# Modulation columns by matrix products and experts with stationary weights in an adaLN transformer block on eight cores

## The edit

Two parts. First, the sa and ca columns come from eight small matmuls on TensorE (`front_columns`), one VectorE operation adds 0 or 1 to them (`keep_front`), and VectorE alone scales and shifts the transposed tokens, in four pieces of 256 columns; six of the matmuls on idle data at the start are left out. Second, groups 2 to 7 hold the weights stationary in blocks of 128 and stream both tiles at once (256 tokens). The result is already turned, so the product needs no transposes. The routing weights must then lie along the columns: ScalarE repeats each of them 32 times (`widen`), TensorE transposes that, twice per group (`spread`), and VectorE multiplies silu by it (`weigh_silu`). The expert columns of a group are interleaved on the host so that each block of 128 has 32 columns of each expert. The three blocks of a group form two spans, of two blocks and of one.

```diff
+SPANS = [(0, 2), (2, GK)]
-WARM_FIRST, WARM_HALF, WARM_TURN, WARM_NORM = 14, 10, 6, (0, 2, 0)
+WARM_FIRST, WARM_HALF, WARM_TURN, WARM_NORM = 14, 4, 6, (0, 2, 0)
 # TensorE
+            def front_columns(b):
+                pe.wait_ge(ld_mod[b], 16)
+                for q in range(2):
+                    for c in range(C):
+                        last = nc.tensor.matmul(front_of(b)[:, q:q + 1], wfront_sb[:, b, c, q, :], c_silu[:, c, 0:1],
+                                                start=(c == 0), stop=(c == C - 1))
+                last.then_inc(front_done, 1)
             turn_h(0)
             keep_warm(WARM_HALF, BK_Y)
+            pe.wait_ge(silu_c, 2)
+            for b in range(C):
+                front_columns(b)
             turn_h(1)
...
-            for s in range(2, STEPS + 3):
-                if 2 < s < STEPS:
-                    gate_up(s, 0)
-                    gate_up(s, 1)
-                if s < STEPS + 2:
-                    turn_hv(s - 2)
-                if s > 2:
-                    down(s - 3)
+            turn_hv(0)
+            gate_up(3, 0)
+            gate_up(3, 1)
+            turn_hv(1)
+            down(0)
+            def blocks_of(g, k, n, dst):
+                a, b = SPANS[n]
+                for q in range(a, b):
+                    rows = slice(q * P, (q + 1) * P)
+                    for c in range(C):
+                        last = mm3(dst[:, q - a, :], gu_hi[g % ERING][:, c, k, rows], gu_lo[g % ERING][:, c, k, rows],
+                                   h2_hi[:, c, :], h2_lo[:, c, :], c == 0, c == C - 1, shared=True)
+                return last
+            def up_turned(g):
+                for n in range(len(SPANS)):
+                    if g == FIRST:
+                        pe.wait_ge(hv_done, OLD - 1 + n)
+                    else:
+                        pe.wait_ge(hTlo_done, spans_of(g - 2) + n + 1)
+                    blocks_of(g, 1, n, upT(n)).then_inc(upT_done, 1)
+            def spread(g):
+                pe.wait_ge(widened, g - FIRST + 1)
...
+                for t in range(QT):
+                    last = nc.tensor.transpose(spread_of(g)[:, t * P:(t + 1) * P], w_wide[:, g % 2, t, :], id_f[:, :])
+                last.then_inc(spread_done, 1)
+            gate_turned(FIRST)
+            turn_hv(2)
+            down(1)
+            up_turned(FIRST)
+            turn_hv(3)
+            down(2)
+            spread(FIRST)
+            gate_turned(FIRST + 1)
+            down(3)
+            spread(FIRST + 1)
+            up_turned(FIRST + 1)
+            for g in range(FIRST + 2, GROUPS):
+                down_turned(g - 2)
+                spread(g)
+                gate_turned(g)
+                up_turned(g)
+            for g in range(GROUPS - 2, GROUPS):
+                down_turned(g)
 # ScalarE
-            act.wait_ge(cols_ready, 2)
-            act.wait_ge(h_turned, 2)
-            shift_scale(h_f[:, 0], PS[:, BK_H[0], :], 0, 0).then_inc(h_act, 1)
-            act.wait_ge(h_act, 1)
+            act.wait_ge(h_dve, 2)
             copy(h_hi[:, 0], h_f[:, 0]).then_inc(hhi_done, 1)
...
+            for g in range(FIRST, GROUPS):
+                for n in range(len(SPANS)):
+                    silu_turned(g, n)
+                if g == FIRST:
+                    hv_high(2)
+                    widen(g)
+                if g + 1 < GROUPS:
+                    widen(g + 1)
+                if g + 2 < GROUPS:
+                    split_gu(g + 2, 0)
+                if g == FIRST:
+                    hv_high(3)
+                    split_gu(g + 2, 1)
+                for n in range(len(SPANS)):
+                    high_turned(g, n)
+                if FIRST < g < GROUPS - 2:
+                    split_gu(g + 2, 1)
+                if g + 1 < GROUPS:
+                    split_d(g + 1)
 # VectorE
+            def shifted_tokens(half, c):
+                dve.wait_ge(h_turned, half + 1)
+                nc.vector.tensor_scalar(h_f[:, c, half * 2 * P:(half + 1) * 2 * P], turned_half(half, c),
+                                        mod[:, C + c:C + c + 1], mod[:, c:c + 1], ALU.mult, ALU.add).then_inc(h_dve, 1)
             moments(0)
             norm(0)
             moments(1)
-            dve.wait_ge(silu_c, 1)
-            dve.wait_ge(ld_mod[0], 16)
-            mod_columns(0, 0)
             norm(1)
-            dve.wait_ge(ld_mod[1], 16)
-            mod_columns(0, 1)
-            shifted_tokens()
+            keep_front()
+            for c in range(C):
+                for half in range(2):
+                    shifted_tokens(half, c)
...
+            def weigh_silu(g, n):
+                a, b = SPANS[n]
+                dve.wait_ge(spread_done, g - FIRST + 1)
+                dve.wait_ge(silT_done, spans_of(g - 1) + n + 1)
+                nc.vector.tensor_tensor(silT[:, a:b, :], spread_of(g).unsqueeze(1).to_broadcast([P, b - a, Q]),
+                                        silT[:, a:b, :], ALU.mult).then_inc(silT_weighed, 1)
+            for g in range(FIRST, GROUPS):
+                for n in range(len(SPANS)):
+                    weigh_silu(g, n)
+                for n in range(len(SPANS)):
+                    times_up_turned(g, n)
+                for n in range(len(SPANS)):
+                    low_turned(g, n)
```

More of the change, by code:

```diff
@@ L37 @@
 SIL = 5
+FIRST = 2
+OLD = FIRST * QT
+SHARE = P // GE
+SPANS = [(0, 2), (2, GK)]
 HELD = 4
@@ L59 @@
 BK_T = [5, 4]
-BK_H = [2, 4]
+BK_H = [[2, 4], [3, 5]]
+BK_FRONT = 6
 BK_ROWS = 0
@@ L66, with build @@
 BK_OUT = [7, 6]
-def build(nc, x, xo, c_rows, wcols, wcols2, wrows, rwT, rope, ident, maskf, wfirst, wqk, wv, wo, wgu, wd, out):
+def build(nc, x, xo, c_rows, wfront, wcols2, wrows, rwT, rope, ident, maskf, wfirst, wqk, wv, wo, wgu, wd, out):
     ctx = ExitStack()
@@ L139, in build @@
         c_silu = ab("c_silu", [P, C, P])
-        wcols_sb = ab("wcols_sb", [P, 2, 2 * C, M])
+        wfront_sb = ab("wfront_sb", [P, C, C, 2, P])
+        wcols_sb = ab("wcols_sb", [P, 2 * C, M])
+        zero_one = ab("zero_one", [P, 2])
         wrows_sb = ab("wrows_sb", [P, C, 2 * M])
@@ L151, in build @@
         rot_lo = ab("rot_lo", [P, 2, T + Q], F32R)
-        product = [[cosx[:, q * M:(q + 1) * M] for q in range(3)] + [sinx[:, 0:M]],
-                   [xn[:, q, :] for q in range(2 * C)]]
+        product = [xn[:, q, :] for q in range(2 * C)]
         negmax = ab("negmax", [P, 2, QT])
@@ L181, in build @@
         h2_lo = sb("h2_lo", [P, C, Q], F32R)
+        silT = sb("silT", [P, GK, Q])
+        w_wide = sb("w_wide", [P, 2, QT, P])
+        hT_hi = sb("hT_hi", [P, 2, GK, Q], F32R)
+        hT_lo = sb("hT_lo", [P, 2, GK, Q], F32R)
         PS = ctx.enter_context(nc.psum_tensor("PS", [P, 8, T], F32))
@@ L244, in build @@
         cols_ready = sem("cols_ready")
+        front_done = sem("front_done")
+        front_ready = sem("front_ready")
         gate_bound = sem("gate_bound")
@@ L308, in build @@
         down_done = sem("down_done")
+        gateT_done = sem("gateT_done")
+        upT_done = sem("upT_done")
+        widened = sem("widened")
+        spread_done = sem("spread_done")
+        silT_done = sem("silT_done")
+        silT_weighed = sem("silT_weighed")
+        hT_done = sem("hT_done")
+        hThi_done = sem("hThi_done")
+        hTlo_done = sem("hTlo_done")
+        downT_done = sem("downT_done")
         out_ready = sem("out_ready")
@@ L339, in steps_of, with spans_of, gateT, upT @@
             return max(n for n, (gg, _) in enumerate(ORDER) if gg <= g) + 1 if g >= 0 else 0
+        def spans_of(g):
+            return len(SPANS) * (g - FIRST + 1) if g >= FIRST else 0
+        def gateT(n):
+            a, b = SPANS[n]
+            return PS[:, BK_GATE[n], 0:(b - a) * Q].rearrange("p (k q) -> p k q", q=Q)
+        def upT(n):
+            a, b = SPANS[n]
+            return PS[:, BK_UP[n], 0:(b - a) * Q].rearrange("p (k q) -> p k q", q=Q)
+        def spread_of(g):
+            return PS[:, BK_TURN[g % 2], 0:Q]
         def up_of(s):
@@ L347, in h2_of, with turned_half, front_of @@
             return PS[:, BK_H2[t][c], P:2 * P]
+        def turned_half(half, c):
+            return PS[:, BK_H[half][c], 0:2 * P]
+        def front_of(b):
+            return PS[:, BK_FRONT, 2 * b:2 * b + 2]
         def row_of(n):
@@ L419, in _ @@
             for b in range(C):
-                sp.dma_start(wcols_sb[:, 0, 2 * b:2 * b + 2], wcols[b]).then_inc(ld_mod[b], 16)
+                sp.dma_start(wfront_sb[:, b], wfront[b]).then_inc(ld_mod[b], 16)
             load_head(0)
@@ L425, in _ @@
             load_v(1)
-            sp.dma_start(wcols_sb[:, 1], wcols2).then_inc(ld_mod2, 16)
+            sp.dma_start(wcols_sb[:, :, :], wcols2).then_inc(ld_mod2, 16)
             load_qk(1)
@@ L480, in turn_h @@
                     for c in range(C):
-                        last = nc.tensor.transpose(PS[:, BK_H[c], j * P:(j + 1) * P],
```

(162 more changed lines are left out.)

4 lines of the change are left out of this document (2 added, 2 removed).

## The program it belongs to

```python
mod = (_silu(L0_c) @ L0_wmod).reshape(4, 6, 1, -1)
sa, ca, ga, sb, cb, gb = (mod[:, i] for i in range(6))     # ga, gb: bounded away from 0
h = _layernorm(x) * (1 + ca) + sa
x = x + ga * attention(h)                                  # causal, rotary, 16 heads
h = _layernorm(x) * (1 + cb) + sb
probs = softmax(h @ router_w.T)
rw, sel = top_k(probs, 8); rw = rw / sum(rw)
for e in range(32):
    w_e = sum(where(sel == e, rw, 0), -1)
    acc += ((silu(h @ wg[e]) * (h @ wu[e])) @ wd[e]) * w_e[:, None]
x = x + gb * acc
```

## Where the time went without the edit

| | |
|---|---|
| median of 3 runs | 197.53 us (197.30 to 197.61) |
| the profiled execution's own time | 197.59 us |
| its span, slowest core | 195.6 us (cores 194.4 to 195.6) |
| TensorE busy | 187.7 us (96%) |
| VectorE, ScalarE, GpSimd busy | 133.5, 134.7, 131.6 us |
| granted TensorE clock | 1.00 (0.999 on one core) |

### One profiled run, no edit

How to read it: one execution, slowest core, us unless ns; L and a number is a source line. 1 busy time by engine, 2 the same in 40 slices (tenths; PEclk the granted TensorE clock), 3 DMA queues, 4 the chain that set the end, 5 groups by cost and what they waited for, 6 DMA issues and landing times.

```text
span 195.6 us, 3676 instructions; the slowest of 8 cores (194.4 to 195.6 us)
## 1 busy us (share of the span) xinstructions
PE 187.7 (96%) x1192; PEld 168.0 (86%) x1192; DVE 133.5 (68%) x335; ACT 134.7 (69%) x296; POOL 131.6 (67%) x92
## 2 busy tenths in 40 slices
PE   7689999999999999999999999999999999999993
PEld 2348878898998898899999999997999999999992
DVE  2578998886769768667687778866893534425544
ACT  4076697998798999788779878847776566654230
POOL 0324279899889999996696975631499996694000
PEclk9999999999999999999999999999999999999999
DMA  6999960998202006107700110000026666110001
GB/s 125 278 292 319 335 204 5 231 292 287 103 0 107 3 0 170 51 0 164 267 3 0 9 73 3 0 0 3 2 50 210 235 233 242 27 58 0 3 0 54
DMA packets 6914, 21.70 MB, mean 111 GB/s; under 512 B 880, under 2 KB 1392, under 8 KB 6896
## 3 DMA queue, kind: packets, MB, share of 16 engines
q1 hardware_dynamic: 6896, 21.47, 35.5%
HBM read 21.20 MB, written 0.26 MB: 110 GB/s over the span
## 4 chain that ended last, share of the span: by engine, by line
PE 61%; POOL 13%; issue 7%; DVE 7%; ACT 6%; DMA 4%; SPq 1%; ACTq 0%; DVEq 0%; POOLq 0%
PE PS L461 17%; PE PS L463 15%; PE PS L462 15%; POOL rot_lo L1333 5%; PE PS L589 4%; DMA raw_qk<-wfirst 4%; POOL rot_f L1360 3%; PE PS L740 3%; PE PS L575 3%; POOL v_lo L1333 2%; POOL gu_lo L1333 2%; ACT rot_hi L784 1%; ACT prob L863 1%; DVE PS L1101 1%; DVE sinx L1093 1%
## 5 line engine op out<-in xcount | busy, mean ns | idle before, releaser
L1333 POOL TENSOR_TENSOR gu_lo<-raw_gu,gu_hi 128x768 fp32r<-128x768 f32 x16 | 29.7, 1870 | 7.0 <-ACT gu_hi L784 3.8
L1333 POOL TENSOR_TENSOR rot_lo<-rot_f,rot_hi 128x768 fp32r<-128x768 f32 (+1 forms) x15 | 26.6, 1771 | 11.7 <-ACT rot_hi L784 11.7
L1286 DVE SCALAR_TENSOR_TENSOR hv<-PS,w_tok,sil 128x96 f32<-128x96 f32 x64 | 15.8, 310 | 22.9 <-PE PS L463 22.8
L1360 POOL TENSOR_TENSOR rot_f<-cosx,sinx 128x768 f32<-128x768 f32 x14 | 25.8, 1846 | 0.3 <-DVE sinx L1094 0.3
L1101 DVE CUSTOM_DVE_ANT_0 PS<-PS,mask 128x512 f32<-128x512 f32 (+1 forms) x32 | 17.5, 576 | 12.0 <-PE PS L463 11.8
L1333 POOL TENSOR_TENSOR qk_lo<-raw_qk,qk_hi 128x512 fp32r<-128x512 f32 x16 | 20.6, 1289 | 6.3 <-ACT qk_hi L784 6.3
L863 ACT ACTIVATE prob<-PS,negmax 128x256 f32<-128x256 f32 (+1 forms) x31 | 17.7, 576 | 10.4 <-DVE negmax L1101 10.3
L1090 DVE TENSOR_TENSOR cosx<-PS,rope_sb 128x768 f32<-128x768 f32 x16 | 15.3, 956 | 8.7 <-PE PS L463 8.7
L461 PE MATMUL PS<-h_hi,qk_hi 128*128 128x256 f32 (+1 forms) x62 | 21.1, 340 | 0.2 <-POOL qk_lo L1333 0.2
L463 PE MATMUL PS<-h_hi,qk_lo 128*128 128x256 f32 (+1 forms) x62 | 20.8, 336 | 0.0
L462 PE MATMUL PS<-h_lo,qk_hi 128*128 128x256 f32 (+1 forms) x62 | 20.8, 335 | 0.0
(11 more groups left out here) (164 smaller groups left out, 559.7 us busy)
## 6 DMA issues: line engine op xcount, KB each, us to landing
raw_gu<-wgu SPq DMA_DIRECT2D x8, 768.0 KB, 7.2
raw_qk<-wqk SPq DMA_DIRECT2D x7, 512.0 KB, 4.7
raw_d<-wd SPq DMA_DIRECT2D x8, 384.0 KB, 4.8
raw_v<-wv SPq DMA_DIRECT2D x4, 512.0 KB, 9.6
raw_o<-wo SPq DMA_DIRECT2D x4, 512.0 KB, 9.5
xn<-x SPq DMA_DIRECT2D x2, 256.0 KB, 4.0
wcols_sb<-wcols SPq DMA_DIRECT2D x2, 256.0 KB, 6.4
raw_qk<-wfirst SPq DMA_DIRECT2D x2, 256.0 KB, 8.8
```

The source lines that it names most:

```text
L1286: last = nc.vector.scalar_tensor_tensor(hv[:, s % HV, cols], up[:, cols], w_tok[:, t, g * GE + e:g * GE + e + 1], sil[:, s % SIL, cols], A ...
L1333: return nc.gpsimd.tensor_tensor(dst, src, hi.bitcast(F32), ALU.subtract)
L1360: nc.gpsimd.tensor_tensor(rot_f[:, :], cosx[:, :], sinx[:, :], ALU.add).then_inc(rotated, 1)
```

## On the chip

Change in run time: -1.2%.

The changed kernel is faster: the ratio of its time to that of the kernel before is 0.9877, 95% interval 0.9851 to 0.9904. It took 194.91 and 195.03 us against 197.53, which is 2.5 to 2.6 us less. In 9 of 12 runs of the changed kernel, and in 6 of 27 of the kernel before, the cores of one or both dies were granted a TensorE clock of about 0.85 and the changed kernel took 210.9 us or more, and such runs and cores are left out of every other number here.

What follows compares the result with a forecast made beforehand. The prediction took an always busy TensorE to bound the experts, and a chain through ScalarE's shift the start: 197.53 - 2.1 (groups) - 0.2 (last wait) - 0.5 (start) = 194.7 us, 193.9 to 196.0 eight times in ten.

Steps and rivals of the forecast that it cites:

- TensorE is the limit among the experts: Expert matmuls, 146 to 188 us: TensorE busy for 42.00 of 42.00 us, so each of its microseconds is one of the span.
- A group goes from 7.02 to 6.67 us, 2.1 us in six groups: Expert groups of 256 tokens: two spreading transposes replace six of the product; 0.35 us less per group, 2.1 over six.
- The last down projection waits for its low half, and this wait, 0.2 us, goes: End of the experts: the wait for the last low half goes behind the previous group's down projection, saving 0.2 us.
- The chain through VectorE and ScalarE fits between two up projections: Expert groups: ScalarE, VectorE and GpSimd each do under 6 us of work per group, so they should stay hidden.
- The rival with 0.5 us of wait in each group: Experts: the new chain misses its 4.5 us, TensorE stands some 0.5 us per group, start gains nothing; 198.3 us; slower 0.05.
- The start gains 0.5 us: Start: without ScalarE's 512-column shift the first high half comes 0.7 us sooner; 0.5 us counted after a partial loss.
- Part of the start's gain is lost to the load of raw_o: Before the first softmax: ScalarE waits for raw_o until 23.44 us, so of 0.7 us gained only 0.5 is counted.
- The sum: Whole kernel: 197.53 us less 2.1 (groups), 0.2 (last wait) and 0.5 (start) gives 194.7 us.

## Review

### Why the prediction came out right, and which of its steps missed

The forecast was 194.7 us with 193.9 to 196.0; 194.9 and 195.0 us were measured. The main cause of the outcome is that four of six transposes per expert group are gone from a TensorE that never waits: with six transposes per group put back into the changed kernel, a group took 7.06 us for 6.62, and first expert matmul to last down matmul 57.76 us for 55.13, where the kernel before has 57.9. The change as a whole gave 2.8 us there. The number came out right in part by luck: one term of its sum was not there at all, and two others were larger than forecast.

- **TensorE is the limit among the experts.** Right: it is busy for 41.00 of 41.00 us after the change as well, and the second half of the change alone, with the old start, took 194.6 to 195.8 us and had the whole gain (ratio 0.9848, 0.9798 to 0.9898).
- **A group goes from 7.02 to 6.67 us, 2.1 us in six groups.** The mechanism was right and the size a little low: 6.62 us, 2.4 in six. The pieces are as the rows of before gave them. A matmul of 256 columns is issued every 0.119 us and one of 384 every 0.176, so 36 of the first cost 4.28 us and 24 of the second 4.22; two transposes with the switch to matmuls behind them cost 0.21 us, six in two runs of three 0.66. This bears on a statement of the Trainium skill, "TensorE: Matmul & The Clock Gate", section "Back-to-back issue gap": for an isolated matmul at full clock the gap is N/2.4 + 2.5 ns. By it, as an estimate, 36 matmuls of 256 columns and 24 of 384 differ by twelve times 2.5 ns, 0.03 us; in the trace they differ by 0.06 us. The trace agrees that the columns cost the same either way, but its gaps lie 12 and 16 ns above N/2.4 and not 2.5, and the measured gaps decide.
- **The last down projection waits for its low half, and this wait, 0.2 us, goes.** Right in kind, and mis-sized: the six groups explain 2.4 of the 2.8 us, and the rest, about 0.4, is the end. Before, the last down projection started 0.39 us after the matmul ahead of it instead of 0.12, which is 0.27 of it; after the change it follows in step. The last 0.1 was not followed further.
- **The chain through VectorE and ScalarE fits between two up projections.** Right: VectorE is busy for 23 and ScalarE for 24 of 41 us, and no matmul waits for either. The rival with 0.5 us of wait in each group did not come.
- **The start gains 0.5 us.** This step failed. With the first half of the change alone the kernel took 197.66 us, within the 197.49 to 199.31 us of six runs of the kernel before on the same chip, and the cores' spans were no shorter: 195.4 us in the mean over all its runs for 195.2. The prediction took the chain through the load of the first weights and ScalarE's shift, left the eight small products out of the sum, had VectorE's first two quarters done by the time ScalarE needs them, and let the first high half (of the scaled and shifted tokens, which the first keys need) come 0.7 us sooner. That chain is the one of five of the eight cores of the kernel before. But right beside it lies another, through TensorE's queue, which works in order, and the new start hangs on that one: the small products stand in it between the first and the second turned blocks. They are sixteen instructions of 0.106 us, 1.69 us in all, and the six idle matmuls that left were 1.3 us; then VectorE needs 1.23 us to take the columns over and shift two quarters of the tokens (256 columns each), where ScalarE's one shift had taken 0.81. From the start of the first transposes of the tokens (the first turned block) to that of the first high half the new start takes 4.46 us on most cores and up to 5.01; the old one takes 4.16 on most cores where its chain is TensorE's queue, and up to 5.05 where the first weights land late. So the new start is ahead on some cores and behind on others, and the two about cancel. The Trainium skill, same page, section "Step-by-step: what each phase is for", says that matmuls stay in program order and only loads of stationary data are pulled ahead; the trace agrees: with the new start alone the second normed tokens of core 2 were ready at 9.59 us (8.86 and 0.73 for the norm), and their turned blocks started only at 10.40, behind the last small product.
- **Part of the start's gain is lost to the load of raw_o.** Wrong as well, though it cost nothing. In the kernel before, ScalarE took raw_o up at 23.16 us on core 3, after a wait of 1.28 us, and at 21.77 on core 0 without a wait. Both have their first high half at 11.72 us, and from it to the last down matmul it is 179.84 and 180.02 us. On all eight cores it is 179.8 to 180.1, with first high halves between 11.02 and 12.34 us, so a first high half that comes sooner is passed on whole.
- **The sum.** Predicted were 2.1 + 0.2 + 0.5 = 2.8 us; it was about 2.4 + 0.4 among the experts and nothing, or 0.2 lost, at the start, and 2.5 to 2.6 in the time. Errors of opposite sign nearly cancelled. The mean of the spans fell by 2.6 us (194.9 to 192.3). In each of the two runs one core stood out, at 193.2 us (mean clock 0.989) and 193.1 us (0.998). The first is likely a cost of the new start that the prediction did not have: on one core of a later run of the same kernel, with a mean clock of 0.989 too, the granted clock was 0.76 in the mean from 9 to 16 us, and the way from the first high half to the last down matmul took 0.7 us more than on core 0. Of the cores of all runs, 13 of 132 have a mean clock of 0.989 to 0.991 with the new start and 2 of 210 with the old one. With the last four idle matmuls left out as well they are 21 of 28 (0.981 to 0.991), and with the four kept but the tokens shifted 512 columns at a time as before, 1 of 44. So fewer idle matmuls are part of the cause but not all of it. The core of 193.2 us has no trace of its own; for the core at 0.998 the reason is open.

### What to carry to other kernels

On an engine that never waits, count its instructions, small ones too: a turned product that spares four transposes per group is worth their time to the tenth of a microsecond, and a formulation that leaves the result in the layout of its next use is the way to spare them. The same count decides against moving a small job to that engine at a moment when its queue is the chain: here the eight small products, with what VectorE does behind them, took back what the shorter start was to give. A half of a change that gains nothing by itself is best left out: the experts' half alone took 194.6 to 195.8 us and both together 194.7 to 195.0, and the start's half alone was no faster than the kernel before. Before pricing a start, read the chain on several cores: the slowest core of one execution may be the one whose loads were late, and show another chain than the rest.

### What the runs showed of the hardware that was not expected

- Back-to-back float32 transposes of 128 by 128 cost 0.11 us each on a full TensorE (24 more of them: 2.63 us), nearly as much as a float32r matmul of 256 columns (0.119).
- A plain float32 matmul of one column appears as two instructions, each with its own load of 128 by 128 stationary values, at 0.106 us apiece; each of the two is as dear as a transpose, so a product of one column (0.21 us) costs as much as two of them.
- Four idle matmuls of 512 columns (0.86 us) at 8 us decide on some cores whether the granted clock holds. Without them the mean from 9 to 16 us was 0.76 on three of four cores, on core 0 after short products and transposes that kept TensorE busy for 2.41 of 4 us, and it stayed at 1.00 on the fourth. With them it still fell to 0.76 on one core of the changed kernel, after 3.26 busy of 4 us; what decides was not settled here.
